# Two attentions of a layer in one tile pipeline, and a later mixing step for the guarded attention

### What does this kernel compute?

```python
x = x + _L1_attn_ref(_layernorm(x, axis=-1), ...)
x = x + _L1_xattn_ref(ctx_1024, _layernorm(x, axis=-1), ...)
x = x + _L1_ffn_ref(_layernorm(x, axis=-1), ...)
...
def _L1_xattn_ref(encoded, decoded, Wq, bq, Wk, bk, Wv, bv, gamma, beta):
    q = decoded @ Wq.T + bq
    k = encoded @ Wk.T + bk
    v = encoded @ Wv.T + bv
    ...
    qk = jnp.einsum('bhqd,bhkd->bhqk', q, k)
    qk = jnp.where(jnp.isnan(qk), -jnp.inf, qk)
    attn = jax.nn.softmax(qk, axis=-1)
    attn = jnp.where(jnp.isnan(attn), 0.0, attn)
    v = jnp.where(jnp.isnan(v), 0.0, v)
    z = jnp.einsum('bhqk,bhkd->bhqd', attn, v)
    z = z.reshape(B, Sq, D)
    x = z + decoded
    mu = jnp.mean(x, axis=-1, keepdims=True)
    var = jnp.var(x, axis=-1, keepdims=True)
    return (x - mu) * jax.lax.rsqrt(var + LN_EPS) * gamma + beta
```

### What was edited?

The attention and the cross attention of one layer become one pipeline of 128 tiles, with per-stage semaphores that all live through the pair; the barrier, the clearing and the unfilled steps between the two are gone. The ninth attention remains a pipeline of its own. In L1_xattn the mix works on tile `it - 6` instead of `it - 5`; VectorE guards tile `it - 5` ahead of the division of the mixed values, where before it guarded tile `it - 4` as the last thing in a step; the store and load of z and the second norm come one step later, too. The other functions of the attention do the same work with the waits written per stage.

```diff
+CHAINS = [["L0_attn", "L0_xattn"], ["L1_attn", "L1_xattn"], ["L2_attn", "L2_xattn"], ["L3_attn", "L3_xattn"], ["L3_ffn"]]
...
 def depth_of(name):
 
-    return {"L1_xattn": 11, "L3_xattn": 10}.get(name, 8)
+    return {"L1_xattn": 12, "L3_xattn": 10}.get(name, 8)
+
+
+def mix_back(name):
+
+    return 6 if name == "L1_xattn" else 5
 
 
 def post_back(name):
 
-    return {"L1_xattn": 8, "L3_xattn": 7}[name]
+    return {"L1_xattn": 9, "L3_xattn": 7}[name]
...
+class Chain:
+    def __init__(self, names):
+        self.names, self.steady, self.total = names, None, TILES * len(names)
...
+    def stage(self, it, back):
+        if self.steady is not None:
+            return self.steady
+        return (it - back) // TILES if 0 <= it - back < self.total else None
+
+    def part(self, it, back):
+        s = self.stage(it, back)
+        return None if s is None else Part(self.names[s], self.did[s], it - back - TILES * s)
...
+    def run(self, eng, step, depth=None):
+        at = 0
+        for s, name in enumerate(self.names):
+            lead = depth or max(depth_of(n) for n in self.names[max(0, s - 1):s + 1])
+            first = -(-(TILES * s + lead) // NB)
+            last = TILES * (s + 1) // NB
+            for it in range(at, NB * first):
+                step(it, it % NB)
+            self.steady = s
+            with eng.Fori(first, last) as group:
+                for u in range(NB):
+                    step(NB * group + u, u)
+            self.steady = None
+            at = NB * last
+        for it in range(at, self.total + (depth or depth_of(self.names[-1])) - 1):
+            step(it, it % NB)
...
+def after(eng, c, signal, it, back, each=1):
+    if c.steady is None and it < back:
+        return
+    s = c.steady if c.steady is not None else min(len(c.names) - 1, (it - back) // TILES)
+    if signal in c.did[s]:
+        count = it - back - TILES * s + 1
+        eng.wait_ge(c.did[s][signal], each * (count if c.steady is not None else min(TILES, count)))
...
 def attention_pe
-        if mixes:
-            pe.wait_ge(k.exp_done, upto(it, 5, ends))
-            pe.wait_ge(k.v_done, upto(it, 5, ends))
+        if mixes is not None:
+            after(pe, c, "exp_done", it, mb)
+            after(pe, c, "v_done", it, mb)
...
-        if mixes:
+        if mixes is not None:
             for hh in range(HEADS // 2):
-                mm = mix(b5, hh)
-            mm.then_inc(k.o_psum, 1)
+                mm = mix(mixes, (par - mb) % NB, hh)
+            mm.then_inc(mixes.did["o_psum"], 1)
...
 def attention_dve
+        if guard is not None:
+            after(dve, c, "guard_done", it, 5)
+            nc.vector.tensor_scalar(k.probT[:, b5, :], k.probT[:, b5, :], 0.0, None,
+                                    ALU.max).then_inc(guard.did["exp_done"], 1)
+        mixes, mb = c.mixing(it)
...
-        if name == "L1_xattn" and active(it, 4, ends):
-            dve.wait_ge(k.guard_done, upto(it, 4, ends))
-            nc.vector.tensor_scalar(k.probT[:, b4, :], k.probT[:, b4, :], 0.0, None, ALU.max).then_inc(k.exp_done, 1)
...
 def build
-            if stage in ATTENTIONS:
-                with phase(k, attention_semaphores), nc.Block() as block:
+            for names in CHAINS:
+                if stage != names[0]:
+                    continue
+                c = Chain(names)
+                with phase(k, c.semaphores), nc.Block() as block:
```

More of the change, by code:

```diff
@@ L278 @@
 NB = 3
[L281 to L332, removed]
@@ L349, in upto, with __init__, columns @@
     return max(0, min(count, it - back + 1))
[L352 to L371, removed]
+class Part:
+    def __init__(self, name, did, tile):
+        self.name, self.did, self.tile = name, did, tile
+        self.a = ATTENTIONS.index(name)
+        self.softmax = name != "L3_xattn"
+        self.projects = name != "L1_xattn"
+        self.cross = name in CROSS
+        self.added = name in MASK_ROWS or name == "L1_attn"
+    def columns(self):
+        return bass.ds(self.tile * P, P)
@@ new lines, with semaphores, name, mixing @@
+class Chain:
+    def __init__(self, names):
+        self.names, self.steady, self.total = names, None, TILES * len(names)
+    def semaphores(self, k, new):
+        self.yv_psum, self.front_psum = new("yv_psum"), new("front_psum")
+        self.did = [{signal: new(f"{signal}_{name}") for signal in signals(name)} for name in self.names]
+    def stage(self, it, back):
[5 more added lines that the diff above has]
+        return None if s is None else Part(self.names[s], self.did[s], it - back - TILES * s)
+    def name(self, it, back):
+        if self.steady is not None:
+            return self.names[self.steady]
+        return self.names[max(0, min(len(self.names) - 1, (it - back) // TILES))]
+    def mixing(self, it):
+        for back in (5, 6):
+            part = self.part(it, back)
+            if part is not None and mix_back(part.name) == back:
+                return part, back
+        return None, None
+    def normed(self, it, later):
+        for name in POST_NORM:
+            back = post_back(name) + later
+            part = self.part(it, back)
+            if part is not None and part.name == name:
+                return part, back
+        return None, None
+    def fronts(self, it):
+        if self.steady is not None:
+            return it
+        return min(self.total + (1 if self.names[-1] == "L3_xattn" else 3), it)
+    def run(self, eng, step, depth=None):
[14 more added lines that the diff above has]
+            step(it, it % NB)
@@ L374, in head_pos @@
 def head_pos(g, h):
     return (g % 2) * 512 + (g // 2) * GH * S + h * S
[L379 to L410, removed]
@@ L413, in attention_pool, with attention_loads, stage_loads, passed @@
-def attention_pool(k, pool, name):
-    nc = k.nc
[L416 to L422, removed]
+def attention_loads(k, sp, c):
+    def stage_loads(s, name):
+        did, first = c.did[s], TILES * s
+        def passed(sem, value):
+            if positive(value):
+                sp.wait_ge(sem, value)
+                sp.sem_inc(did["loads_passed"], 1)
+        def step(it, par, ends):
+            par += first
+            if active(it, 1, ends):
+                passed(c.yv_psum, first + it - 3)
+                passed(did["ctx_loaded"], 32 * upto(it - 1, 1, ends))
+                buf = (par - 1) % NB
+                sp.dma_start(k.ctxT[:, buf, 0:P],
+                             k.d["ctxT"][:, bass.ds((it - 1) * P, P)]).then_inc(did["ctx_loaded"], 16)
+                sp.dma_start(k.ctxT[:, buf, P:P + S],
+                             k.d["ctxT"][:, bass.ds((it - 1) * P, S)]).then_inc(did["ctx_loaded"], 16)
+            if name == "L1_xattn" and active(it, 7, ends):
+                passed(did["z_stored"], 32 * upto(it - 1, 7, ends))
+                passed(did["on_done"], upto(it, 7, ends))
+                for b in range(2):
+                    sp.dma_start(k.z_dram[bass.ds((it - 7) * P + S * b, S), :]
+                                  .rearrange("s c -> (s c)").rearrange("(h q d) -> q h d", h=HEADS, d=HD),
+                                 k.o[S * b:S * b + S, (par - 7) % NB, :].rearrange("p (h d) -> p h d", d=HD)
+                                 ).then_inc(did["z_stored"], 16)
+            if name == "L1_xattn" and active(it, 8, ends):
+                passed(did["z_loaded"], 16 * upto(it - 1, 8, ends))
+                passed(did["z_stored"], 32 * upto(it, 8, ends))
+                passed(did["post_sum"], upto(it, 11, ends))
+                sp.dma_start(k.z[:, (par - 8) % NB, :],
+                             k.z_dram[bass.ds((it - 8) * P, P), :]).then_inc(did["z_loaded"], 16)
+        tile_pipeline(sp, step, depth_of(name), unroll=NB)
+    for s, name in enumerate(c.names):
+        if name in CROSS:
+            stage_loads(s, name)
@@ new lines, in attention_pool, with step @@
+def attention_pool(k, pool, c):
+    nc = k.nc
+    def step(it, par):
+        b1, b2, b3 = ((par - back) % NB for back in (1, 2, 3))
+        start, norm, keys = c.part(it, 0), c.part(it, 1), c.part(it, 2)
+        guarded = c.part(it, 3)
+        if guarded is not None and guarded.name != "L1_xattn":
+            guarded = None
+        post, pb = c.normed(it, 0)
+        if c.steady is None and it == TILES and c.names[0] == "L0_attn":
+            pool.wait_ge(k.loaded_late, k.late_total)
+        if start is not None:
+            after(pool, c, "mv_done", it, 0)
@@ L428, in step @@
-            pool.wait_ge(k.rstd_done, upto(it, 0, ends))
-            if name == "L1_xattn":
-                wait(pool, k.v_raw, upto(it, 3, ends))
+                                    ALU.pow).then_inc(start.did["rstd_done"], 1)
+            after(pool, c, "rstd_done", it, 0)
+            after(pool, c, "v_raw", it, 3)
             nc.gpsimd.tensor_tensor(k.nmr[:, par, 0:1], k.negmean[:, par, 0:1], k.rstd[:, par, 0:1],
[L432 to L443, removed]
@@ L444, in step @@
```

(207 more changed lines are left out.)

385 lines of the change are left out of this document (160 added, 225 removed).

### What did one profiled run look like?

How to read it: one execution, slowest core, us unless ns; L and a number is a source line. 1 busy time by engine, 2 the same in 40 slices (tenths; PEclk the granted TensorE clock), 3 DMA queues, 4 the chain that set the end, 5 groups by cost and what they waited for, 6 DMA issues and landing times. The chain is left out here.

```text
span 5613.3 us, 286641 instructions
## 1 busy us (share of the span) xinstructions
PE 4269.2 (76%) x120935; PEld 3390.4 (60%) x120944; DVE 3162.7 (56%) x11206; ACT 1923.5 (34%) x5305; POOL 2217.1 (39%) x4133
## 2 busy tenths in 40 slices
PE   6989975254899877734799898618886988858987
PEld 5877753132566667722577786415555877747866
DVE  3545569532344577779554455573333656765556
ACT  3544421011343333323454453102223543325632
POOL 3434420176333466610233442007883436643310
PEclk9989987555899766666899999759997989979999
DMA  3000001333100111100000001203431000000001
GB/s 83 4 6 18 18 20 43 71 63 57 27 0 0 21 27 27 27 12 0 2 0 1 20 19 31 49 13 77 79 66 35 0 5 19 17 7 2 0 2 30
DMA packets 379914, 139.90 MB, mean 25 GB/s; under 512 B 216118, under 2 KB 372870, under 8 KB 379430
## 3 DMA queue, kind: packets, MB, share of 16 engines
q1 hardware_dynamic: 344822, 107.59, 8.2%
q0 software_dynamic: 34816, 28.34, 3.6%
HBM read 91.45 MB, written 43.85 MB: 24 GB/s over the span
## 5 line engine op out<-in xcount | busy, mean ns | idle before, releaser
L855 DVE TENSOR_REDUCE rowmax<-ps 128x16 f32<-128x1024 f32 x512 | 627.1, 1225 | 795.1 <-PE ps L541 795.1
L559 PE MATMUL ps<-qT,kblock 32*64 32x64 f32 x36864 | 982.0, 235 | 34.1 <-issue 27.8
L559 PEld LDWEIGHTS ps<-qT,kblock 32*64 32x64 f32 x36864 | 812.6, 140 | 82.2 <-issue 33.7
L423 POOL TENSOR_TENSOR vareps<-meanvar,eps 128x1 f32<-128x1 f32 x576 | 109.6, 190 | 1824.7 <-DVE negmean L834 1824.7
L541 PE MATMUL ps<-kblock,qT 32*64 32x128 f32 x16384 | 824.7, 304 | 7.4 <-issue 6.7
L583 PE MATMUL ps<-v,probT 64*64 64x64 f32 x36864 | 800.4, 234 | 11.0 <-ACT probT L759 4.4
L583 PEld LDWEIGHTS ps<-v,probT 64*64 64x64 f32 x36864 | 717.0, 147 | 111.6 <-issue 107.5
L759 ACT ACTIVATE probT<-ps 128x1024 f32<-128x1024 f32 x512 | 524.5, 1024 | 735.7 <-PE ps L570 735.0
L460 POOL TENSOR_TENSOR kblock<-kT,key_scale 128x512 f32<-128x512 f32 x576 | 603.2, 1047 | 86.0 <-ACT kT L739 60.3
L541 PEld LDWEIGHTS ps<-kblock,qT 32*64 32x64 f32 x16384 | 498.0, 142 | 145.0 <-issue 116.7
L642 PE MATMUL ps<-consts,xn 128*128 128x128 f32 x576 | 193.4, 336 | 373.2 <-ACT xn L744 158.5
(11 more groups left out here) (324 smaller groups left out, 9224.2 us busy)
## 6 DMA issues: line engine op xcount, KB each, us to landing
ctxT<-in_ctxT SPq DMA_DIRECT2D x256, 64.0 KB, 1.8
held<-in_g_w SPq DMA_DIRECT2D x16, 836.0 KB
ctxT<-in_ctxT SPq DMA_DIRECT2D x256, 32.0 KB, 1.8
table<-prob SPq DMA_DIRECT2D x32, 256.0 KB, 2.4
x_dram<-x_res SPq DMA_DIRECT2D x32, 256.0 KB, 2.3
x_res<-x_dram SPq DMA_DIRECT2D x16, 512.0 KB, 7.3
x_res<-in_x SPq DMA_DIRECT2D x8, 512.0 KB, 7.2
x_res<-in_e_w SPq DMA_DIRECT2D x64, 64.0 KB, 1.8
```

The lines of the kernel that those rows point to most:

```text
L559: mm = nc.tensor.matmul(out, k.kblock[rows, buf, h, S * b:S * b + S], k.qT[rows, buf, S * b:S * b + S], start=not softmax or (first and h ...
L855: nc.vector.tensor_reduce(spread, heads, AX.X, ALU.max).then_inc(k.max_raw, 1)
```

### How fast was the old version?

| what | value |
|---|---|
| time, median of 3 runs | 5614.79 us (5605.18 to 5621.99) |
| the profiled execution | 5615.16 us, span 5613.3 us |
| TensorE busy (matmul) | 4269.2 us, 76% |
| VectorE busy | 3162.7 us, 56% |
| GpSimd busy | 2217.1 us, 39% |
| ScalarE busy | 1923.5 us, 34% |
| mean granted TensorE clock | 0.847 |
| row maximum (line 855) | x512, 627.1 us, idle before it 795.1 us for the query scores |

### Faster or slower?

Run time went down by 1.6%.

The changed kernel takes 5519.36 us (median of 4 runs, 5512.95 to 5526.88) where the kernel before takes 5609.99 us (median of 4). The ratio is 0.9837, with a 95% interval of 0.9813 to 0.9862: faster by 91 us, with 5445 us forecast. The profiled execution has a span of 5510.4 us.

The account below looks back on a forecast made before the run. L1_xattn was taken as bound by the loop of TensorE and VectorE, 7.0 us a tile, just above VectorE's own 6.9. The sum 90 - 5 + 76 + 8 = 169 us gave 5445 us, range 5390 to 5510.

Parts of the forecast that it names:

- 85 us for the mix: L1_xattn with the mix a step later: 90 us gained on 64 tiles, less about 5 us for the drain.
- 84 us for the seams: The four seams between joined stages: 76 us from closing the gaps and 8 us from tiles after them.
- TensorE needs only the row maximum of the step before: L1_xattn: with the mix a step later the guard leaves TensorE's loop and stays in VectorE's own work.
- the new pace of 7.0 us: L1_xattn after the change: 7.0 us a tile, 1.4 less than before, on 64 tiles.
- two limits for the new pace: L1_xattn: VectorE's work with small gaps, 6.9 us a tile, and the loop through TensorE and VectorE's chain, 7.0 us.
- the 1.4 us that the prediction gave it: L1_xattn: the gain a tile from the later mix, 8.4 to 7.0 us, making 90 us on 64 tiles.
- VectorE was busy: L1_xattn: VectorE's busy time was taken as 6.3 us a tile, plus an estimated 0.6 us of gaps, a floor of 6.9.
- The 5 us for the longer drain: End of the pipeline: the step added to the drain by the later mix costs about 5 us.
- where 19 were said: Seam of L0: 24.1 us between maxima against 5.4 in a filled pipeline, 19 us lost, taken at each of four seams.
- 2 us a seam: Tiles after each seam: slower because the clock falls in unfilled steps; estimated gain 2 us a seam, 8 us in all.
- The strongest way to a slower kernel: A neighbouring stage of 64 tiles, throttled without the pauses, takes 3 us more a tile: 192 us, about 5720 us; slower 0.02.

### Why was the prediction right in its direction and wrong in its size?

The main cause of the measured 91 us is two gains that add up: with only the seams closed the kernel takes 60 us less, and with only the mix of the guarded attention one step later 40 us less. The forecast was 169 us, of which 85 us for the mix and 84 us for the seams. So the later mix gave less than half of its term, and the seams gave about 70% of theirs.

**Right: the guard was in TensorE's path in L1_xattn and leaves it.** Before, TensorE waited 37.6 us in a 240 us stretch for VectorE's guard. Afterwards that wait is not in the list, and the pace went from 8.41 to 7.77 us a tile. The gain did not come as less waiting, though: over 44 tiles TensorE's idle time was 1.80 us a tile before and 1.91 after, as another wait took the guard's place. Its own work fell from 6.62 to 5.85 us a tile, with the granted clock at 0.75 instead of 0.64. The prediction had kept the low clock in its sum. Why the clock rose, and how much of the gain it made by itself, no run shows.

**Wrong: with the guard gone, "TensorE needs only the row maximum of the step before".** This is the step that failed, and with it the new pace of 7.0 us in place of the measured 7.77. The prediction priced two limits for the new pace, VectorE's own work and the loop of TensorE and VectorE, and took 7.0 us from them. There was a third, through GpSimd. VectorE's statistics release GpSimd; GpSimd does the root, the guards of v and the second norm's small steps, and only then the key block, which ended 5.5 us after it began that step (2170.18 to 2175.64); TensorE uses the block one step later and had idled 3.39 us for it. With the guard gone, this wait came forward: 53.3 us in 300, in 21 of 39 steps. With the key block moved ahead of the guards of v, and nothing else changed, the pace fell from 7.77 to 6.68 us and the kernel by 55 to 61 us. So the forecast pace is reached once this third limit is gone. But the two limits did not lie one behind the other, as a sum by the tightest loop has it: with the mix left where it was, the early key block gave nearly as much, 8.31 to 7.32 us a tile. The later mix by itself was worth 0.54 to 0.64 us a tile with the key block late or early, never the 1.4 us that the prediction gave it. The sign of it stood in the trace of before: 9.7 us of TensorE's wait in 4 of 28 steps were for the key block, the second entry of the list of waits, and it was not priced.

**Sizes within that term.** The estimate of 7.0 us for the other loops came close in its number: with the key block out of the way the pace was 6.68 us, and 7.03 us with an idle GpSimd operation of the same size in its old place. In its reasons it was partly luck. It took the clock as 0.65, and the clock was 0.80. It put VectorE's own work at 6.9 us, and VectorE was busy for 5.4 us a tile (273.40 us of 340, with 51 row maxima). TensorE waited for the exponentials of ScalarE (44.3 us in 340), and for the row maximum only 6.3 us. The 64 tiles were priced from the 8.4 us of the middle, while the mean of the 64 before was 8.17 us (514.5 us from first to last). So even a middle at 7.03 us, with 439.2 us from first to last, gave 75 us less and not 90. The 5 us for the longer drain do not show: with the later mix alone the stage took 39.5 us less from first to last and the kernel 40.

**The key block also slowed VectorE, but that was not the main bound after the change.** With the mix one step earlier, as before the change, an earlier key block cut the four VectorE operations behind the row maximum from 1.92 to 1.35 us, while the pace went from 8.31 to 7.32 us. The Trainium skill, page "SBUF — State Buffer", section "Who interferes with whom", says that a VectorE instruction with two SBUF inputs contends with a GpSimd instruction that reads SBUF; the trace agrees, with the last of the small operations, whose two inputs lie in SBUF, at 0.545 us on average with the key block in its old place and 0.208 us with it early. After the change the three small ones, without the guard, took 0.80 us together and 0.60 us with the key block early, a fifth of the 1.09 us that this move gave. With an idle multiplication in the key block's old place they were back at 0.78 us, and 0.74 of the 1.09 us stayed gained.

**Too large: the seams.** The gap between two stages closed as forecast, by 17.8 us at L0, 15.9 at L1 and 16.8 at L2, where 19 were said. But the prediction added 2 us a seam for tiles that would run at the full clock again. The clock did come back at L0 (0.92 from 368 to 450 us, where it had been 0.79), and the pace of these tiles did not. A loop would need 75 us for the 14 tiles around the seam of L0 (6 at 5.12 and 8 at 5.54); they took 106.1 us before and still take 91.1. These steps are straight code, and the tiles that had run in partly filled steps before are now full steps in it.

When 12 more steps behind each seam were written out, the 12 tiles there took 16.5 us more at L0 and 20.0 us more at L2, so 1.4 to 1.7 us a tile, and the kernel about 35 us more. In such a stretch the instruction queue moved 18 packets where the loop had 1, TensorE's granted clock was 0.88 instead of 1.00, and it idled 8.9 us of 70, against 1.5, without waiting for another engine. At L3, whose second stage has fewer matmuls a step (about 138 in 5.6 us), the written-out steps lost nothing. The Trainium skill, page "Runtime: NRT & Kernel Launch", section "Instruction fetch mechanics", says that the sequencer streams a long program and that the cost at each block is mostly hidden. The steps at L3 agree (67.1 us written out, 68.2 in the loop). For those at L0 and L2, with some 200 matmuls and as many weight loads in 5 us, the measurement differs, if the loading is the cause. How much of the 1.4 to 1.7 us is the loading itself and how much the lower clock was not separated.

**Not seen: a slow clock that spreads.** The strongest way to a slower kernel that the prediction named was a neighbouring stage at the lower clock. The paces in the middle of the other stages with softmax are the same to 0.02 us in both traces (5.12, 5.54, 6.88 and 5.11 us), and in L1_xattn the granted clock rose from 0.65 to 0.75.

### What carries over to other kernels?

When a change takes one wait out of a loop, list every input of the engine that waited and follow each back through the engines in their program order, over more than one step: here the second entry in the list of waits was the next bound, and a helper engine's order of work inside a step decided it. Set the busy and the idle time of that engine a tile side by side, before and after: here the idle time stayed and the busy time fell with a higher granted clock. Put the operation that another engine needs first at the front of the helper's step; here moving one operation was worth 55 to 61 us, and taking the guard out of the loop 40. And when pipelines are joined, price the tiles at the seam at the pace that the trace shows at the ends of its loops, not at the loop's own pace.

### What did the runs show of the hardware?

Straight code can be slower than the same steps in a loop: 6.9 us a tile instead of 5.5 at L0, 6.8 instead of 5.1 at L2, with the granted clock at 0.88 in one such stretch instead of 1.00. At L3_xattn, with 25 matmuls a us where the loop at L0 has 39, it was not (5.6 us and 5.7). In L1_xattn TensorE's own work for the same matmuls took 6.62 us a tile at a granted clock of 0.64, 5.85 at 0.75 and 5.46 at 0.80. Small VectorE operations on SBUF that take 0.17 us by themselves took up to 0.91 us while GpSimd multiplied 128x512 elements beside them, as here in the timeline of the kernel with only the pairs joined:
```profile
2154.12 1.04 POOL L533 TENSOR_TENSOR kblock<-kT,key_scale 128x512 f32<-128x512 f32 x1
2154.28 0.91 DVE L942 TENSOR_TENSOR rowmax<-rowmax 128x16 f32<-128x16 f32 x1
```
